# One loop in place of two, and a twelve-row product widened to 128 rows, in a graph-network layer

## The chip, the cores and the metric

One core of one Trainium2 chip runs the whole kernel. The metric is the device time of the kernel in microseconds (us), lower is better. A core has five engines that run their own instruction streams side by side and wait for each other through semaphores: TensorE (PE, with its weight loads PEld), VectorE (DVE), ScalarE (ACT), GpSimd (POOL) and SyncE (SP), which here only starts transfers.

## The reference

There are 50,000 nodes with 128 features and 50,000 edges, sorted by destination. `h` is `x`:

```python
msg_in = jnp.concatenate([h[src], h[dst], w[:, None]], axis=1)
msg = jax.nn.relu(msg_in @ W1 + b1) @ W2 + b2
agg = jax.ops.segment_max(msg, dst, num_segments=n)
deg = jax.ops.segment_sum(jnp.ones((dst.shape[0],), jnp.int32), dst, num_segments=n)
agg = jnp.where((deg > 0)[:, None], agg, jnp.zeros((), h.dtype))
upd_in = jnp.concatenate([h, agg], axis=1)
y = jax.nn.relu(upd_in @ U1 + c1) @ U2 + c2
out = _layernorm(x + y, axis=-1)
```

## The kernel before

Edges and nodes are cut into 98 chunks of 512 each (NC = 98, CH = 512, Q = 4 groups of 128). All products are float32, the large ones split into a high and a low part (`_hi`, `_lo`) that go through TensorE as fp32r products of 512 columns; transposes and the products with `u1a` and `u2` are plain float32 and take two passes, which the profile shows as two matmuls.

The edge stage computes the messages of one chunk of edges. GpSimd gathers the source rows with four indirect transfers (`gather`, L295), TensorE turns them (`turn_rows`, L862). The destination rows come from a window of 640 consecutive rows of `x`: VectorE builds 0/1 columns `pick` (`pick_columns`, L703) and the rest `window_lo` of the window (L707), and TensorE multiplies window and pick (`pick_rows`, L874). `layer_1` adds into `hid_ps` the product of the edge weight (L894: `w1c12` has 12 rows, three bf16 parts of the weight times three of the weight column, and three of the bias with ones) and six fp32r products of source and destination (L880 to L882). ScalarE and VectorE split the hidden layer (`hidden` L531, `hidden_rest` L694), `layer_2` multiplies it by W2, ScalarE adds the bias (`messages`, L537), VectorE takes a running maximum over edges of one destination (`run_maximum`, L718), TensorE turns it back (`turn_maxima`, L912), ScalarE copies it (`message_rows`, L545) and stores it to `msg_rows` in HBM (`store`, L550).

The node stage follows when all edge chunks are done but for a joint of six turns. It loads a window of 640 rows of `msg_rows` (`ewindow`, L421), picks the row that holds each node's maximum (`pick_ends`: DVE L752, PE L928; the window's rest is taken by GpSimd, `ewindow_rest`, L321), does the update layers (`update_1`: L936 and three fp32r products; `update_hidden`, L572; `update_2`, L944), adds `x` (`residual`, L759), turns the sums (`turn_sums`, L955), and normalises (`statistics` L765, `moments` L772, `deviation` L576, `factors` L777, `shifts` L781, `normalise` L584).

The order of the work on each engine is written by hand: a list of pairs (lag, step). In turn t the engine does, in the order of the list, each step for chunk t - lag. `pipelines` runs one loop with the edge list, a joint, and another loop with the node list. The PSUM banks are shared between the stages: `src_ps`, `hi_ps`, `lo_ps` and `hid_ps` serve both, `turn_sums` uses four banks in turn; `sum_T` is `max_T` and `agg_hi`, `agg_lo` are `src_hi`, `src_lo` under other names.

Of the kernel before, what the change touches and what calls it, by code (L numbers as in the profile page):

```python
# [5 lines left out]
def gnn_layer(nc, x, src, dst, edge_weight, W1, b1, W2, b2, U1, c1, U2, c2, src_cols, dst_near, dst_grid, dst_cols, next_cols, w_rows_in, x_cols, out):  # L6
# [24 lines left out]
    Q = 4  # L31
# [20 lines left out]
    CHECKS = CH + 7 * GRID + 7  # L52
# [5 lines left out]
    JOINT = 6  # L58
    FIRST_ROWS = 12
    assert STEP_AT_LEAST[-1] == CH and (2 * SLOTS - 1) * 160 * Q + WIN <= FIRST_ROWS * CH  # L60

# [7 lines left out]
    with ExitStack() as ctx:  # L69
# [27 lines left out]
        w1c12 = sb("w1c12", [12, D], BF16)  # L97
# [29 lines left out]
        w12 = sb("w12", [12, SLOTS, CH], BF16)  # L127
# [32 lines left out]
        sum_banks = (msg_ps, row_ps, small_ps, spare_ps)  # L160
# [49 lines left out]
        def turn(stages, t, turn_slot, tail):  # L210

            for lag, step in stages:
                c = t - lag
                if isinstance(t, int) and not 0 <= c < NC:
                    continue
                step(c, (turn_slot - lag) % SLOTS, tail if isinstance(c, int) and c == NC - 1 else P)

        def turns(eng, stages, first, end, tail, at):
# [4 lines left out]
            for t in range(first, head):  # L223
                turn(stages, t, t % SLOTS, tail)
            with eng.Fori(head, rest - SLOTS + 1, SLOTS) as t:
                for k in range(SLOTS):
                    turn(stages, t + k, k, tail)
            for t in range(rest, end):
                if t in at:
                    at[t]()  # L230
                turn(stages, t, t % SLOTS, tail)

        def pipelines(eng, edge_stages, node_stages, at):

            turns(eng, edge_stages, 0, NC, P, at)
            for i in range(JOINT):
                if NC + i in at:
                    at[NC + i]()
                turn(edge_stages, NC + i, (NC + i) % SLOTS, P)
                turn(node_stages, i, i % SLOTS, TAILP)  # L240
            turns(eng, node_stages, JOINT, NC + max(lag for lag, _ in node_stages), TAILP, {})

        def pipeline(eng, stages, tail):

            turns(eng, stages, 0, NC + max(lag for lag, _ in stages), tail, {})
# [33 lines left out]
        def _(pool):  # L279
# [24 lines left out]
            def windowed():  # L304
                for c in range(SLOTS, NC):
                    pool.wait_ge(s_turned, c - SLOTS + 1)
                    gather(c)
                    if c == 4 * SLOTS:
                        pool.wait_ge(s_found_idx, 1)
                        pool.wait_ge(s_dst_rows, 16)  # L310
                        pool.indirect_dma_start(out=found[:, :], out_offset=None, in_=dst_rows[:, :],
                                                in_offset=bass.IndirectOffsetOnAxis(ap=row_i[:, 0:1].bitcast(U32), axis=0)).then_inc(s_found, 16)

                def ewindow_rest(c, slot, parts):
                    pool.wait_ge(s_ehi, c + 1)
                    pool.nop(nofuse=True)
                    pool.wait_ge(s_epick, c + 1)
                    pool.nop(nofuse=True)
                    pool.wait_ge(s_epicked, c - 1) if later(c, 2) else pool.wait_ge(s_picked, NC)
                    pool.nop(nofuse=True)  # L320
                    pool.tensor_tensor(window_lo[:, slot % 2, :, :], ewindow[:, slot, :, 0:D],  # L321
                                       window_hi[:, slot, :, :].bitcast(F32), ALU.subtract).then_inc(s_elo, 1)

                pipeline(pool, [(1, ewindow_rest)], tail=TAILP)
# [24 lines left out]
        def _(sp):  # L349
# [29 lines left out]
            def windowed():  # L379
# [21 lines left out]
                def load_first_messages():  # L401
                    sp.wait_ge(s_beyond, 16)
                    for two in range(2):
                        sp.wait_ge(s_rows_out[two], 16 * FIRST_ROWS // 2)
                    sp.wait_ge(s_ebase, 1)
                    for c in range(SLOTS):
                        load_rows(c, c)

                def load_messages(c, slot, parts):
                    if not later(c, SLOTS):  # L410
                        return
                    if isinstance(c, int) and c == 2 * SLOTS:
                        for two in range(2):
                            sp.wait_ge(s_rows_out[two], 16 * (NC // 2))
                    sp.wait_ge(s_elo, c - SLOTS + 1)
                    sp.wait_ge(s_enode, c - SLOTS + 1)
                    load_rows(c, slot)

                def load_rows(c, slot):
# [8 lines left out]
                def store_out(c, slot, parts):  # L428
# [612 lines left out]
```

## Time and profile before

| | |
|---|---|
| time, median of 3 runs | 959.93 us (952.36 to 962.77) |
| profiled execution: its own time | 956.42 us |
| profiled execution: its span | 954.5 us, mean granted TensorE clock 0.996 of full speed |
| busy share of the span | PE 95%, PEld 74%, DVE 88%, ACT 81%, POOL 57% |
| transfers | 199.30 MB, mean 209 GB/s |

The span runs from the first to the last instruction. Matmuls are pipelined and their ends are modelled, so durations of neighbouring matmuls overlap; the distance from start to start is what one costs. A busy share is an average over stages with different limits.

### The profile page before, as it was taken

How to read it: one execution, taken by the hardware profiler on the slowest of the kernel's cores; microseconds unless marked ns; L12 is line 12 of the kernel's file. 1: busy time of each engine (PE TensorE's matmuls, PEld its weight loads, DVE VectorE, ACT ScalarE, POOL GpSimd, SP SyncE). 2: the span in 40 equal slices, each digit the busy share in tenths (PEclk: the TensorE clock that was granted, in tenths of full speed). 3: DMA queues.
4: the chain of work that ended last, by engine and by line, in shares of the span. 5: the costliest groups of instructions: out<-in, count | busy, mean ns of one | idle time of the engine just before them, and what ended most of it. 6: DMA issues, size and time to landing. Idle time of an engine off the chain costs nothing.

```text
span 954.5 us, 22238 instructions
## 1 busy us (share of the span) xinstructions
PE 907.3 (95%) x4808; PEld 703.6 (74%) x4808; DVE 842.7 (88%) x2698; ACT 769.5 (81%) x1577; POOL 542.9 (57%) x503
## 2 busy tenths in 40 slices
PE   0999999999999899999999899999999999999995
PEld 0788877777777787787777677777777777777774
DVE  7899899999999799999997888888888888888885
ACT  2578787777778677787777699999999999999997
POOL 7777777777777777777773333333333333333331
PEclk9999999999999999999999999999999999999999
DMA  8678878888878688878877477777777777777772
GB/s 256 160 220 228 222 223 232 218 224 221 228 213 227 194 229 230 224 214 232 230 213 209 142 200 206 199 210 204 201 207 207 200 203 211 199 205 208 204 202 96
DMA packets 216660, 199.30 MB, mean 209 GB/s; under 512 B 19134, under 2 KB 171898, under 8 KB 216628
## 3 DMA queue, kind: packets, MB, share of 16 engines
q1 hardware_dynamic: 187878, 145.03, 55.8%
q0 software_dynamic: 12624, 25.92, 12.0%
q10 hardware_dynamic: 16126, 28.01, 7.8%
q8 instruction: 10, 0.16, 0.1%
q14 instruction: 22, 0.18, 0.1%
HBM read 145.21 MB, written 53.67 MB: 208 GB/s over the span
## 4 chain that ended last, share of the span: by engine, by line
PE 52%; POOL 28%; issue 10%; DMA 6%; DVE 2%; ACT 1%; ACTq 0%; DVEq 0%
POOL src_rows L295 28%; PE src_ps L944 9%; PE hid_ps L936 9%; PE lo_ps L928 7%; PE hi_ps L928 6%; PE hid_ps L880 4%; DMA msg_rows<-max_rows 4%; PE hid_ps L882 3%; PE hid_ps L881 3%; DMA src_rows<-in_x_dram,src_idx 2%; PE lo_ps L874 1%; PE hi_ps L874 1%; PE small_ps L955 1%; PE msg_ps L955 1%; PE spare_ps L955 1%
## 5 line engine op out<-in xcount | busy, mean ns | idle before, releaser
L295 POOL DMA_INDIRECT src_rows<-in_x_dram,src_idx x392 | 387.5, 989 | 121.1 <-issue 117.7
L321 POOL TENSOR_TENSOR window_lo<-ewindow,window_hi 128x640 fp32r<-128x640 f32 x98 | 152.7, 1558 | 270.7 <-DVE pick L752 268.6
L703 DVE TENSOR_SCALAR pick<-place,win_row 128x284 fp32r<-128x284 f16 (+4 forms) x490 | 149.6, 370 | 4.5 <-issue 4.5
L874 PE MATMUL hi_ps<-pick,window_hi 128*128 128x284 f32 (+4 forms) x490 | 131.3, 287 | 9.4 <-DVE window_lo L707 9.1
L752 DVE TENSOR_SCALAR pick<-count,ewin_node 128x264 fp32r<-128x264 f16 (+4 forms) x490 | 139.3, 352 | 0.6 <-PE lo_ps L928 0.4
L718 DVE TENSOR_TENSOR_SCAN max_T<-restart,max_T,spare_ps 128x512 f32<-128x512 bf16 x97 | 123.6, 1274 | 14.8 <-ACT spare_ps L537 13.3
L531 ACT ACTIVATE hid_hi<-hid_ps 128x512 fp32r<-128x512 f32 x98 | 58.7, 599 | 93.1 <-PE hid_ps L882 92.9
L928 PE MATMUL hi_ps<-pick,window_hi 128*128 128x264 f32 (+4 forms) x490 | 128.7, 284 | 1.6 <-issue 1.6
L874 PE MATMUL lo_ps<-pick,window_lo 128*128 128x284 f32 (+4 forms) x490 | 128.7, 298 | 0.0
L928 PE MATMUL lo_ps<-pick,window_lo 128*128 128x264 f32 (+4 forms) x490 | 127.9, 294 | 0.0
L944 PE MATMUL src_ps<-hid_T,u 128*128 128x512 f32 x196 | 105.8, 621 | 1.7 <-DVE max_T L759 1.0
L874 PEld LDWEIGHTS hi_ps<-pick,window_hi 128*128 128x128 f32 x490 | 93.7, 191 | 15.3 <-DVE pick L703 9.5
L936 PE MATMUL hid_ps<-x_T,u1a 128*128 128x512 f32 x196 | 100.4, 594 | 0.0
L874 PEld LDWEIGHTS lo_ps<-pick,window_lo 128*128 128x128 f32 x490 | 93.8, 191 | 4.3
L928 PEld LDWEIGHTS hi_ps<-pick,window_hi 128*128 128x128 f32 x490 | 92.1, 188 | 6.3 <-issue 2.0
L928 PEld LDWEIGHTS lo_ps<-pick,window_lo 128*128 128x128 f32 x490 | 92.3, 188 | 4.4
L565 ACT ACTIVATE src_hi<-hi_ps 128x512 fp32r<-128x512 f32 x98 | 58.5, 597 | 33.8 <-PE lo_ps L928 33.8
L694 DVE SCALAR_TENSOR_TENSOR hid_lo<-hid_ps,hid_hi 128x512 fp32r<-128x512 f32 x98 | 67.3, 687 | 20.6 <-ACT hid_hi L531 19.5
L707 DVE TENSOR_TENSOR window_lo<-window,window_hi 128x640 fp32r<-128x640 f32 x98 | 79.7, 814 | 0.0
L511 ACT ACTIVATE window_hi<-window 128x640 fp32r<-128x640 f32 x98 | 71.4, 729 | 9.8 <-issue 9.8
L880 PE MATMUL hid_ps<-src_hi,u1b_hi 128*128 128x512 f32 x98 | 77.4, 789 | 0.8 <-ACT src_lo L566 0.8
L559 ACT ACTIVATE window_hi<-ewindow 128x640 fp32r<-128x640 f32 x98 | 74.6, 761 | 0.0
(133 smaller groups left out, 2110.3 us busy)
## 6 DMA issues: line engine op xcount, KB each, us to landing
ewindow<-msg_rows SPq DMA_DIRECT2D x98, 330.0 KB, 3.8
window<-in_x_dram SPq DMA_DIRECT2D x98, 320.0 KB
msg_rows<-max_rows ACTq DMA_DIRECT2D x98, 264.0 KB
x_T<-in_x_cols_dram SPq DMA_DIRECT2D x98, 256.0 KB, 3.2
out_dram<-out_rows SPq DMA_DIRECT2D x97, 256.0 KB, 3.3
place<-place_rows SPq DMA_DIRECT2D x98, 128.0 KB
restart<-restart_rows SPq DMA_DIRECT2D x98, 128.0 KB
src_rows<-in_x_dram,src_idx POOLq DMA_INDIRECT x392
```

The source lines that it names most:

```text
L295: pool.indirect_dma_start(out=src_rows[:, slot, q, :], out_offset=None, in_=x[:, :], in_offset=bass.IndirectOffsetOnAxis(ap=src_idx[:, c, ...
L321: pool.tensor_tensor(window_lo[:, slot % 2, :, :], ewindow[:, slot, :, 0:D], window_hi[:, slot, :, :].bitcast(F32), ALU.subtract).then_inc ...
L559: act.activation(window_hi[:, slot, :, :], ewindow[:, slot, :, 0:D], ACT.Copy).then_inc(s_ehi, 1)
L703: last = dve.tensor_scalar(pick[:, two, at], place[:, slot, first:end], win_row[:, tile:tile + 1], None, ALU.is_equal)
L707: dve.tensor_tensor(window_lo[:, two, :, :].rearrange(flat), window[:, slot, :, :].rearrange(flat), window_hi[:, two, :, :].rearrange(flat ...
L718: dve.tensor_tensor_scan(max_T[:, two, :], restart[:, slot, :], spare_ps[:, :], max_T[:, 1 - two, CH - 1:CH] if later(c, 1) else RESTART, ...
L752: last = dve.tensor_scalar(pick[:, two, at], count[:, first:end], ewin_node[:, two, tile:tile + 1], None, ALU.is_equal)
L874: last = pe.matmul(bank[:, first:end], part[:, two, tile, :], pick[:, two, at], start=(tile == 0), stop=(tile == 4))
L880: pe.matmul(bank, hi[:, :], in_hi, start=start, stop=False)
L928: last = pe.matmul(bank[:, first:end], part[:, place_of, tile, :], pick[:, two, at], start=(tile == 0), stop=(tile == 4))
L936: pe.matmul(hid_ps[:, :], u1a[:, :], x_T[:, slot, :], start=True, stop=False)
L944: pe.matmul(src_ps[:, :], u2[:, :], hid_T[:, slot % 2, :], start=True, stop=True).then_inc(s_y_mm, 1)
```

## The change

The two loops become one. In each turn every engine does the steps of one edge chunk and of the node chunk eight behind it, in one interleaved list; the loads run up to 14 turns apart. GpSimd gathers chunk t and then takes the rest of node window t - 9. As edge and node work now live side by side, `sum_T`, `agg_hi`, `agg_lo`, `ewindow_lo` and `epick` become tiles of their own, `turn_sums` has two banks in place of four, `turn_maxima` writes into `msg_ps`, and TensorE gets waits that hold an edge step until the node step before it has left a shared bank (and the other way round). The load of a node window waits for the stores of the edge rows that it may need. `normalise` is done in two halves. Besides, `w1c12` and `w12` get 128 rows (rows 12 to 127 of `w1c12` are zero, of `w12` one), so that L894 is a product over 128 rows. One more check of the input is made ahead of the choice between this path and the general one. The reads and results are the same.

```diff
-    JOINT = 6
-    FIRST_ROWS = 12
+    AHEAD = 2
-        w1c12 = sb("w1c12", [12, D], BF16)
+        w1c12 = sb("w1c12", [P, D], BF16)
-        w12 = sb("w12", [12, SLOTS, CH], BF16)
+        w12 = sb("w12", [P, SLOTS, CH], BF16)
-        sum_T = max_T
+        sum_T = sb("sum_T", [P, 2, CH], F32)
-        agg_hi, agg_lo = src_hi, src_lo
+        agg_hi, agg_lo = sb("agg_hi", [P, 2, CH], F32R), sb("agg_lo", [P, 2, CH], F32R)
+        ewindow_lo = sb("ewindow_lo", [P, 2, 5, D], F32R)
+        epick = sb("epick", [P, 2, PICKS], F32R)
-        sum_banks = (msg_ps, row_ps, small_ps, spare_ps)
+        sum_banks = (small_ps, row_ps)
...
+                for t in range(SLOTS, NC + 9):
+                    if t < NC:
+                        pool.wait_ge(s_turned, t - SLOTS + 1)
+                        gather(t)
+                    if t >= 9:
+                        ewindow_rest(t - 9, (t - 9) % SLOTS)
...
                 def load_messages(c, slot, parts):
+                    if not later(c, 1):
+                        sp.wait_ge(s_beyond, 16)
+                        sp.wait_ge(s_ebase, 1)
+                    for ahead in (AHEAD - 1, AHEAD):
+                        needed = min(c + ahead, NC - 2 + (slot + ahead) % 2) if isinstance(c, int) else c + ahead
+                        sp.wait_ge(s_rows_out[(slot + ahead) % 2], landed(needed, slot + ahead, 2))
+                        sp.nop(nofuse=True)
+                    if later(c, SLOTS):
+                        sp.wait_ge(s_elo, c - SLOTS + 1)
+                        sp.wait_ge(s_enode, c - SLOTS + 1)
...
-                pipelines(sp, [(0, load), (1, load_weights), (2, load_restarts)],
-                          [(0, load_messages), (1, load_x_columns), (8, store_out)], at={NC: load_first_messages})
+                pipeline(sp, [(0, load), (9, load_messages), (9, load_x_columns), (2, load_weights), (3, load_restarts), (14, store_out)], at={})
...
-                pipelines(act, [(4, messages), (1, src_columns), (2, hidden), (0, split_window), (1, dst_columns), (5, message_rows), (6, store)],
-                          [(3, agg_columns), (6, deviation), (7, normalise), (0, split_ewindow), (3, update_hidden)], at={})
+                pipeline(act, [(9, update_hidden), (10, deviation), (2, dst_columns), (3, messages), (10, normalise_first), (8, agg_columns),
+                               (7, split_ewindow), (2, hidden), (1, src_columns), (3, message_rows), (10, normalise_last), (0, split_window),
+                               (3, store)], at={})
...
+            dve.memset(w1c12[:, :], 0.0)
             dve.memset(w12[:, :, :], 1.0).then_inc(s_w_ones, 1)
...
-                pipelines(dve, [(4, run_maximum), (1, src_rest), (2, hidden_rest), (0, pick_columns), (5, node_column)],
-                          [(1, end_nodes), (6, factors), (1, pick_ends), (6, shifts), (4, residual), (5, statistics), (5, moments)],
-                          at={NC - 6: find_starts, NC - 4: keep_starts})
+                pipeline(dve, [(10, moments), (1, pick_columns), (10, factors), (1, window_rest), (10, shifts), (9, residual), (3, node_column),
+                               (7, end_nodes), (3, run_maximum), (7, pick_ends), (2, hidden_rest), (1, src_rest), (9, statistics)],
+                         at={3: find_starts, 5: keep_starts})
...
                 def turn_rows(c, slot, parts):
+                    if later(c, 8):
+                        pe.wait_ge(s_sum, c - 7)
                 def pick_rows(c, slot, parts):
+                    if later(c, 7):
+                        pe.wait_ge(s_agg_T, c - 6)
                 def layer_1(c, slot, parts):
+                    if later(c, 7):
+                        pe.wait_ge(s_upd, c - 6)
                 def layer_2(c, slot, parts):
-                        pe.wait_ge(s_msg, c)
+                        pe.wait_ge(s_rows, c)
                 def pick_ends(c, slot, parts):
+                    pe.wait_ge(s_dst_T, edges_through(c + 7))
                 def update_1(c, slot, parts):
-                    pe.wait_ge(s_upd, c) if later(c, 1) else pe.wait_ge(s_hid, NC)
+                    pe.wait_ge(s_hid, edges_through(c + 7))
+                    if later(c, 1):
+                        pe.wait_ge(s_upd, c)
                 def update_2(c, slot, parts):
+                    pe.wait_ge(s_src_lo, edges_through(c + 8))
...
-                pipelines(pe, [(2, layer_1), (1, pick_rows), (5, turn_maxima), (3, layer_2), (0, turn_rows)],
-                          [(4, update_2), (5, turn_sums), (3, update_1), (2, pick_ends)], at={NC - 5: turn_starts})
+                pipeline(pe, [(2, pick_rows), (9, update_2), (3, layer_2), (8, pick_ends), (2, layer_1), (1, turn_rows), (3, turn_maxima),
+                              (9, turn_sums), (8, update_1)], at={4: turn_starts})
```

## Rows read from the trace of the kernel before

**Rows 1.** The page's busy time of each engine over the span

```profile
PE 907.3 (95%) x4808; PEld 703.6 (74%) x4808; DVE 842.7 (88%) x2698; ACT 769.5 (81%) x1577; POOL 542.9 (57%) x503
```

**Rows 2.** Windows, edge and node stretch: us, PE, PEld, DVE, ACT, POOL busy, clock, DMA

```profile
26.00:528.00 502.00, 490.08 (x2733) 394.85 (x2733) 462.56 (x981) 383.69 (x684) 372.98 (x379) 1.00 0.80 219
528.00:943.00 415.00, 412.59 (x2056) 306.01 (x2056) 356.50 (x1639) 374.22 (x864) 151.19 (x98) 1.00 0.71 198
```

**Rows 3.** Groups by line, GpSimd: busy us, mean ns | idle before, what ended it

```profile
L295 POOL DMA_INDIRECT src_rows<-in_x_dram,src_idx x392 | 387.5, 989 | 121.1 <-issue 117.7 <-DMA src_idx<-in_src_cols_dram 1.9 <-PE src_ps L862 1.5
L321 POOL TENSOR_TENSOR window_lo<-ewindow,window_hi 128x640 fp32r<-128x640 f32 x98 | 152.7, 1558 | 270.7 <-DVE pick L752 268.6 <-ACT window_hi L559 2.1
```

**Rows 4.** Timeline, TensorE and its weight loads, one edge turn: start, us

```profile
299.63 0.39 PE L894 MATMUL hid_ps<-w,w1c 12*128 12x512 bf16 x1
299.95 0.50 PE L880 MATMUL hid_ps<-src_hi,w1a_hi 128*128 128x512 f32 x1
300.28 0.40 PE L881 MATMUL hid_ps<-src_hi,w1a_lo 128*128 128x512 f32 x1
...
301.45 0.29 PE L874 MATMUL hi_ps<-pick,window_hi 128*128 128x284 f32 x1
...
302.72 0.73 PE L912 MATMUL row_ps<-ident,max_T 128*128 128x128 f32 x4
303.21 0.48 PE L880 MATMUL msg_ps<-hid_hi,w_hi 128*128 128x512 f32 x1
...
303.99 0.60 PE L862 MATMUL src_ps<-ident,src_rows 128*128 128x128 f32 x4
304.52 0.38 PE L894 MATMUL hid_ps<-w,w1c 12*128 12x512 bf16 x1
...
304.83 0.19 PEld L880 LDWEIGHTS hid_ps<-src_hi,w1a_hi 128*128 128x128 f32 x1 [0.23 <-issue]
```

**Rows 5.** Chain that ended last, one node turn: start, us to the next

```profile
927.01 0.90 PE src_ps L944 x2
927.92 0.47 PE msg_ps L955 x4
928.39 0.86 PE hid_ps L936 x2
929.25 0.23 PE hid_ps L880
...
929.94 0.12 PE hi_ps L928
```

**Rows 6.** Timeline, from layer 1 to the split hidden layer

```profile
306.10 0.39 PE L882 MATMUL hid_ps<-dst_lo,w1b_hi 128*128 128x512 f32 x1
...
306.53 0.60 ACT L531 ACTIVATE hid_hi<-hid_ps 128x512 fp32r<-128x512 f32 x1 [0.96 <-PE hid_ps L882]
...
307.16 0.69 DVE L694 SCALAR_TENSOR_TENSOR hid_lo<-hid_ps,hid_hi 128x512 fp32r<-128x512 f32 x1
```

**Rows 7.** Timeline, VectorE in an edge turn

```profile
303.09 1.41 DVE L703 TENSOR_SCALAR pick<-place,win_row 128x284 fp32r<-128x284 f16 x5
304.42 0.81 DVE L707 TENSOR_TENSOR window_lo<-window,window_hi 128x640 fp32r<-128x640 f32 x1
...
305.23 1.27 DVE L718 TENSOR_TENSOR_SCAN max_T<-restart,max_T,spare_ps 128x512 f32<-128x512 bf16 x1
```

**Rows 8.** Chain that ended last, the first window product and the end

```profile
26.02 0.58 PE hi_ps L874
...
942.56 0.70 ACT hid_T L572
...
943.30 1.14 PE src_ps L944 x2
```

**Rows 9.** A store in the chain that ended last; the load's median to landing

```profile
112.22 5.08 DMA msg_rows<-max_rows
```

```profile
ewindow<-msg_rows SPq DMA_DIRECT2D x98, 330.0 KB, 3.8
```

More of the change, by code:

```diff
@@ L51, in gnn_layer @@
     STEP_AT_MOST = (264, 364)
-    CHECKS = CH + 7 * GRID + 7
+    CHECKS = CH + 7 * GRID + 8
+    AHEAD = 2
+    assert CH + WIN <= (AHEAD + 1) * CH
     DE = D + 4
@@ L208, in gnn_layer, with pipeline @@
         block = ctx.enter_context(nc.Block())
[L210 to L218, printed above, removed]
+        def pipeline(eng, stages, at):
             depth = max(lag for lag, _ in stages)
@@ L222, in turns, with turn @@
             rest = head + (NC - SLOTS - head) // SLOTS * SLOTS
-            for t in range(first, head):
-                turn(stages, t, t % SLOTS, tail)
+            def turn(t, turn_slot):
+                for lag, step in stages:
+                    c = t - lag
+                    if isinstance(t, int) and not 0 <= c < NC:
+                        continue
+                    step(c, (turn_slot - lag) % SLOTS, TAILP if isinstance(c, int) and c == NC - 1 else P)
+            for t in range(head):
+                if t in at:
+                    at[t]()
+                turn(t, t % SLOTS)
             with eng.Fori(head, rest - SLOTS + 1, SLOTS) as t:
                 for k in range(SLOTS):
[L227 to L245, printed above, removed]
+                    turn(t + k, k)
+            for t in range(rest, NC + depth):
+                turn(t, t % SLOTS)
         def tiles(eng, step):
@@ L304, in windowed, with ewindow_rest @@
             def windowed():
[L305 to L314, printed above, removed]
+                pool.wait_ge(s_found_idx, 1)
+                pool.wait_ge(s_dst_rows, 16)
+                pool.indirect_dma_start(out=found[:, :], out_offset=None, in_=dst_rows[:, :],
+                                        in_offset=bass.IndirectOffsetOnAxis(ap=row_i[:, 0:1].bitcast(U32), axis=0)).then_inc(s_found, 16)
+                def ewindow_rest(c, slot):
+                    two = slot % 2
+                    pool.nop(nofuse=True)
                     pool.wait_ge(s_ehi, c + 1)
@@ L577, in deviation, with normalise, normalise_first @@
                                    bias=eps[0:parts, 0:1]).then_inc(s_std, 1)
-                def normalise(c, slot, parts):
+                def normalise(c, slot, parts, quarters):
+                    for q in quarters:
+                        last = act.activation(out_rows[0:parts, slot, q, :], sum_banks[slot % 2][0:parts, q * D:(q + 1) * D], ACT.Identity,
+                                              bias=shift[0:parts, slot, q:q + 1], scale=rstd[0:parts, slot, q:q + 1])
+                    return last
+                def normalise_first(c, slot, parts):
                     act.wait_ge(s_rstd, c + 1)
@@ L704, in pick_columns, with window_rest @@
                     last.then_inc(s_pick, 1)
+                def window_rest(c, slot, parts):
+                    two = slot % 2
                     dve.wait_ge(s_hi, c + 1)
@@ L749, in pick_ends @@
                     dve.wait_ge(s_enode, c + 1)
-                    dve.wait_ge(s_epicked, c - 1) if later(c, 2) else dve.wait_ge(s_picked, NC)
+                    if later(c, 2):
+                        dve.wait_ge(s_epicked, c - 1)
                     for tile, first, end, at in banded(EBANDS):
-                        last = dve.tensor_scalar(pick[:, two, at], count[:, first:end], ewin_node[:, two, tile:tile + 1], None, ALU.is_equal)
+                        last = dve.tensor_scalar(epick[:, two, at], count[:, first:end], ewin_node[:, two, tile:tile + 1], None, ALU.is_equal)
                     last.then_inc(s_epick, 1)
@@ L764, in statistics @@
                     for q in range(Q):
-                        last = dve.bn_stats(stats[0:parts, slot, q, :], sum_banks[slot][0:parts, q * D:(q + 1) * D])
+                        last = dve.bn_stats(stats[0:parts, slot, q, :], sum_banks[slot % 2][0:parts, q * D:(q + 1) * D])
                     last.then_inc(s_moments, 1)
```

73 lines of the change are left out of this document (26 added, 47 removed).

## The prediction

> **What bounds the kernel now.** I read the page's busy line first [rows 1]: TensorE shows 95%, but its ends are modelled, so this doesn't say that it is the limit everywhere. The windows of the two stretches tell more [rows 2]. Both run at the full clock (1.00, the 2.4 GHz level). The edge stretch takes 502.0 us for 98 chunks, 5.12 us each; the node stretch 415.0 us, 4.23 us each. Before, between and behind them lie 26.0 us of setting up and 11.5 us of last chunk.
>
> In the edge stretch the limit is GpSimd. Its groups [rows 3] show 392 gathers of 0.989 us, with 121.1 us of idle time before them, of which 117.7 us ended by nothing but issue, 0.30 us each, and only 1.5 us by TensorE. So a chunk costs 4 x (0.99 + 0.30) = 5.16 us there. TensorE's own turn, read from start to start in the timeline where no wait lies in it [rows 4], is 304.52 - 299.63 = 4.89 us. The difference, 5.12 - 4.89 = 0.23 us a chunk, is TensorE waiting for gathered rows: 23 us in all.
>
> In the node stretch the limit is TensorE: the chain of waits stays on it, `update_2` 0.90, `turn_sums` 0.47, L936 0.86, three products of 0.23, and the ten pick products, which take 302.72 - 301.45 = 1.27 in the edge stage too: 4.19 us [rows 4, 5]. GpSimd idles there: 270.7 us before its 98 subtractions [rows 3].
>
> **Change 1, one loop.** A joint turn has the work of both: TensorE 4.89 + 4.19 = 9.08 us; GpSimd 5.16 + 1.56 and some 0.3 of waits = 7.0 us; ScalarE busy (383.7 + 374.2)/98 = 7.7 us; VectorE (462.6 + 356.5)/98 = 8.4 us, both by recorded durations, which overlap a little [rows 2, 3]. So GpSimd is out of the way, and with it the 0.23 us; TensorE is the limit, VectorE next.
>
> TensorE's order also changes which kind of work follows which. Four transposes cost 0.53 before L894, 0.49 before `layer_2`, 0.47 in the node stage; now twelve stand in a row ahead of L936. At 0.47 each that is 1.41 for 1.49, a gain of 0.08. The first product of `layer_2` cost 303.99 - 303.21 - 2 x 0.23 = 0.32 behind transposes; it now follows `update_2` as L880 follows L936, at 0.23: another 0.08 or 0.09 [rows 4, 5].
>
> **Change 2, 128 rows.** L894 costs 299.95 - 299.63 = 0.32, and the product behind it 300.28 - 299.95 = 0.33, where its like elsewhere cost 0.23. The weight load of that product starts only at 304.83, 0.31 behind L894's start, when L894 has streamed through, and 0.23 us after the load before it [rows 4, 5]. With 128 rows I take both at the common 0.235: a gain of 0.18 us. No row shows a 128-row bf16 product. The ends are 0 (the delay comes from bf16 next to fp32r, and stays) and 0.24 (0.06 more for the transposes ahead, already counted in the 0.08). Above nothing there is no reason for a loss, as fp32r products over 128 rows stream 512 columns in 0.23. I take 0.18 since the other kind of switch, fp32 to fp32r with 128 rows on both sides, costs nothing visible at L936 to L880 [rows 5]. The Trainium skill, TensorEngine Tiling (Array Packing), section Key Properties, says that a change of tiling mode drains TensorE. By that rule the delay goes with the rows; the late weight load agrees, but the trace has no case that parts rows from type.
>
> So TensorE alone would take 9.08 - 0.08 - 0.08 - 0.18 = 8.74 us a turn.
>
> **The wait that comes in.** `update_1` writes the bank `hid_ps` that `layer_1` filled a few steps earlier in the same turn; it waits for `hidden` on ScalarE and `hidden_rest` on VectorE. From the start of layer 1's last product it is 0.43 to ScalarE, 0.63 to VectorE's start, 0.69 for it [rows 6] and 0.04 to TensorE (942.56 + 0.70 to 943.30) [rows 8]: 1.79 us. TensorE meanwhile has that product (0.235) and twelve transposes (1.41): 1.65. It waits 0.14 us, and behind it on TensorE is queued the whole next turn.
>
> Are both engines free by then? I walk the turn from the start of `pick_rows` at 0. TensorE: `pick_rows` to 1.27, `update_2` 2.17, `layer_2` 2.88, `pick_ends` 4.15, `layer_1` 5.80, transposes 7.20, wait, `update_1` from 7.34 to 8.89. ScalarE: `update_hidden` and `deviation` to 1.1, `dst_columns` 1.5 to 2.6 (before `pick_ends` needs it, 2.88), `messages` 3.1 to 3.7, half of `normalise`, `agg_columns` from 4.4, `split_ewindow` to 6.0, and `hidden` wanted at 6.0: no slack. VectorE: `run_maximum` from 3.8 to 5.0 (1.27), `pick_ends` (1.41) to 6.3, `hidden_rest` wanted at 6.6 [rows 7]: 0.3 slack. VectorE then has `src_rest` and `statistics` to 8.6, `moments`, `pick_columns` and `window_rest` of the next turn to about 2.7 in it, `residual` and the small ones to 3.7: 0.1 before the messages come. It is tight in three places, so I add 0.06 for turns in which one of them is late: 8.95 us a turn, bounds 8.75 (no wait at all) and 9.25 (no gain from the rows, 0.18 more, and 0.12 of waits).
>
> The other new waits have more room. The node window c needs the stores up to c + 2. A store takes 5.08 us and the window's load 3.8 [rows 9]; with the issue 9.3 us. `store` of chunk t - 3 is the last step of ScalarE's turn t, and the window built on it is wanted 3.5 us into turn t + 2, 12.4 us later. The load of edge windows that stands behind this wait on SP is wanted two turns later still. GpSimd's gather stands behind its subtraction: it starts it at 6.6, ends at 8.2, gathers until 4.3 in the next turn, for rows wanted almost two turns on. The DMA share goes from 0.80 and 0.71 [rows 2] to about 0.80. Tiles of their own cost nothing. Setting up gets a memset, a column of checks and the early index gather on GpSimd: about 0.5 us.
>
> **The ends of the loop.** Eight edge chunks lead: the first six turns with a window product are edge alone, at 5.1 us (GpSimd again, or the round `layer_2`, `messages`, maximum, turn, copy), 31 us. The first node window waits for its stores and load in such short turns: 3 us once. 92 turns are joint. The last six are nodes alone, in which `update_2` has no edge step ahead of it to cover `update_hidden` (0.70 + 0.24): 4.2 + 0.95, 31 us. The last chunk's way to the end is as before, 12 us.
>
> Sum: 26.5 + 31 + 3 + 92 x 8.95 (823.4) + 31 + 12 = 927 us of span, against 954.5. With the 1.9 us around the span it is 929 beside 956.4; the median of the runs before was 3.5 above its profiled one, and I put half of that on: 931.
>
> **The rivals.** All move the 92 turns, so 0.1 us a turn is 9.2 us.
> (a) The gain of the rows isn't there: +0.18, or 17 us: 948. For: nothing in the trace parts type from rows. Against: the late weight load.
> (b) TensorE doesn't wait, and more switches vanish: 8.7 a turn: 908.
> (c) VectorE becomes the clock, slower than before. Its recorded work is 8.36 us a pair, and today it idles (502.0 - 462.6 + 415.0 - 356.5)/98 = 1.00 us a pair [rows 2]. If the new fixed order keeps that idle time, since it comes from dependences (a wait for `messages`, one for `hidden`, one for `turn_sums`), a turn takes 9.36 and the time is 931 + 92 x 0.41 = 969. It decides for slower from 9.3 a turn, that is from 0.9 us of waits on VectorE. Against: much of today's idle time is slack under GpSimd's and TensorE's limits, and my walk finds 0.1 to 0.5 us of waits. Between it and the forecast, with 0.75 us of waits, lie 9.1 a turn and 945.
> (d) VectorE and GpSimd get in each other's way. `window_rest` reads two tiles of SBUF for 0.81 us [rows 7], GpSimd's subtraction too for 1.56 [rows 3]; today they run in different stretches. If one blocked the other for its whole length each turn, VectorE would take 8.36 + 0.3 + 1.56 = 10.2: 1046. Against: by my walk they stand at 2.0 to 2.7 and 6.6 to 8.2 of a turn. The Trainium skill, SBUF — State Buffer, section SBUF: two separate sides, states such an exclusive lock for these two kinds of instruction; it speaks against this change, and no run here has the two side by side.
>
> **How the numbers follow.** Forecast (8.85 to 9.05 a turn, 922 to 940): 0.50. (b) 0.11. (a) 0.13. Between forecast and (c), 940 to 950: 0.14. (c) 0.09. (d) 0.03. The range 908 to 952 leaves out (c), (d) and the far end of (b) and (a), under 2 in 10. 1% is about what a measurement of this kernel can tell from no change, here 950 and 970. Faster than 950: 0.50 + 0.11 + 0.12 and most of (a), 0.08: 0.81. Slower: half of (c) and (d): 0.07. The same: 0.12.
>
> **What the profile would show.** The idle time of TensorE before L862 with the gathers as releaser gone; GpSimd waiting for L752 in each turn; starts of L894, L880 and L881 0.235 apart, with the weight load ahead; a steady turn near 8.95 us; a small wait of L936 for `hidden_rest`. Wrong would be: L880 still 0.33 long, VectorE in the chain of waits through the loop, GpSimd's subtraction or `window_rest` longer than today, or SP waiting for the stores with ScalarE idle before `split_ewindow`.

## The result and the profile after

The changed kernel takes 946.99 us (median of 8 runs, 945.05 to 949.65) where the kernel before takes 958.27 in the runs beside it: a ratio of 0.989, 95% interval 0.986 to 0.991. It is 1.1% faster; 3% was forecast (931 us; the profiled span is 945.1 us, where the sum came to 927).

The page of the changed kernel, busy time of each engine over the span, which answers to [rows 1]:

```profile
PE 893.5 (95%) x4759; PEld 706.5 (75%) x4808; DVE 831.5 (88%) x2700; ACT 770.6 (82%) x1577; POOL 558.6 (59%) x503
```

The windows of its three stretches (columns as in [rows 2]): edge chunks alone, joint turns, and nodes alone with the last chunk's way out.

```profile
27.07:64.96 37.89, 30.32 (x159) 25.05 (x163) 28.92 (x66) 21.95 (x39) 27.14 (x25) 0.97 0.74 208
64.96:900.30 835.34, 830.42 (x4454) 660.32 (x4498) 757.18 (x2468) 715.23 (x1461) 504.32 (x445) 1.00 0.72 216
900.30:945.10 44.80, 30.53 (x140) 19.85 (x139) 25.53 (x111) 28.56 (x66) 7.69 (x5) 0.94 0.34 111
```

92 joint turns in 835.3 us are 9.08 each, where the two stretches before took 5.12 and 4.23 for a pair, 9.35. Around them lie 27.1, 37.9 and 44.8 us. GpSimd's groups of the changed kernel (columns as in [rows 3]):

```profile
L282 POOL DMA_INDIRECT src_rows<-in_x_dram,src_idx x392 | 403.7, 1030 | 109.4 <-issue 98.3
...
L307 POOL TENSOR_TENSOR ewindow_lo<-ewindow,window_hi 128x640 fp32r<-128x640 f32 x98 | 152.2, 1553 | 261.9 <-DVE epick L745 242.2
```

GpSimd now waits once a turn, for `pick_ends` on VectorE, and no gather is waited for any more. One joint turn of the changed kernel on TensorE, in the timeline (start, us; the last row is `update_1`, the next writer of `hid_ps`), which answers to [rows 4, 5]:

```profile
511.08 0.29 PE L870 MATMUL hi_ps<-pick,window_hi 128*128 128x284 f32 x1
...
512.35 1.09 PE L946 MATMUL src_ps<-hid_T,u 128*128 128x512 f32 x2
512.87 0.79 PE L876 MATMUL msg_ps<-hid_hi,w_hi 128*128 128x512 f32 x1
513.50 0.39 PE L877 MATMUL msg_ps<-hid_hi,w_lo 128*128 128x512 f32 x1
...
513.96 0.29 PE L927 MATMUL hi_ps<-epick,window_hi 128*128 128x264 f32 x1
...
515.23 0.39 PE L891 MATMUL hid_ps<-w,w1c 128*128 128x512 bf16 x1
515.26 0.58 PE L876 MATMUL hid_ps<-src_hi,w1a_hi 128*128 128x512 f32 x1
515.68 0.40 PE L877 MATMUL hid_ps<-src_hi,w1a_lo 128*128 128x512 f32 x1
...
516.62 0.39 PE L878 MATMUL hid_ps<-dst_lo,w1b_hi 128*128 128x512 f32 x1
516.85 0.60 PE L857 MATMUL src_ps<-ident,src_rows 128*128 128x128 f32 x4
517.28 0.64 PE L907 MATMUL msg_ps<-ident,max_T 128*128 128x128 f32 x4
517.76 0.65 PE L953 MATMUL small_ps<-ident,sum_T 128*128 128x128 f32 x4
518.42 1.12 PE L937 MATMUL hid_ps<-x_T,u1a 128*128 128x512 f32 x2
```

The widened product and the one behind it take 515.68 - 515.23 = 0.45 us (0.65 before). `layer_1` ends 516.85 - 511.08 = 5.77 us into the turn, the walk of the prediction had 5.80. The last four transposes would end at 517.76 + 0.48 = 518.24; L937 starts at 518.42, 0.18 later. In the turn before, L937 at 509.42 and the second product behind it at 510.61 lie 1.19 apart, where 0.86 + 0.23 = 1.09 was to be had [rows 5]. The weight load of L937 starts together with it here and not ahead of it:

```profile
518.42 0.30 PEld L937 LDWEIGHTS hid_ps<-x_T,u1a 128*128 128x128 f32 x2 [0.20 <-DVE hid_lo L683]
```

What TensorE waited for, in the timeline of ScalarE and VectorE, as in [rows 6]:

```profile
517.05 0.60 ACT L512 ACTIVATE hid_hi<-hid_ps 128x512 fp32r<-128x512 f32 x1
```

```profile
517.68 0.69 DVE L683 SCALAR_TENSOR_TENSOR hid_lo<-hid_ps,hid_hi 128x512 fp32r<-128x512 f32 x1 [0.23 <-ACT hid_hi L512]
```

That is the chain of the forecast: from 516.62 to 518.42 it takes 1.80 us, 1.79 was forecast. Most turns take 9.02 us, and one in four, the one at the end of the loop body, 9.20.

The waits of the changed kernel (engine, line, what for: us in total, times, longest) name that one too:

```profile
PEld hid_ps L937 <- DVE hid_lo L683: 15.7, 73, 0.7
```

At the start the first node window is late. Chain that ended last, start and us: the store, then the load; VectorE's and ScalarE's waits for it were 4.4 us each.

```profile
50.95 4.03 DMA msg_rows<-max_rows
...
55.76 6.89 DMA ewindow<-msg_rows
```

TensorE stands for 4.74 us meanwhile, and then its granted clock is at the lower of its two levels (0.50 of full speed, 1.2 GHz) for a while; L877 to L878 is 0.43 us there, where it is 0.23 else. Timeline, and the window (columns as in [rows 2]):

```profile
64.18 1.13 PE L907 MATMUL msg_ps<-ident,max_T 128*128 128x128 f32 x4 [4.74 <-DVE max_T L710]
```

```profile
62.90:69.70 6.80, 5.52 (x21) 4.87 (x22) 6.63 (x16) 4.40 (x8) 3.66 (x3) 0.50 0.65 203
```

The first joint turn, from 64.96, takes 10.50 us, though `update_2` and `turn_sums` have no chunk in it yet.

At the end, with nodes alone, turns take 5.46 us: `update_2` waits for `update_hidden`.

```profile
914.17 1.13 PE L946 MATMUL src_ps<-hid_T,u 128*128 128x512 f32 x2 [0.94 <-ACT hid_T L551]
```

### The profile page after: what moved, and what is told of

The parts are those of the page before. It is cut to its first block, busy times and chain, and to the rows that moved or that the text cites. A ratio compares the mean times of both kernels' runs of the same rounds, so it can differ in the third digit from the quotient of the medians.

```text
span 945.1 us, 21889 instructions
## 1 busy us (share of the span) xinstructions
PE 893.5 (95%) x4759; PEld 706.5 (75%) x4808; DVE 831.5 (88%) x2700; ACT 770.6 (82%) x1577; POOL 558.6 (59%) x503
## 4 chain that ended last, share of the span: by engine, by line
PE 90%; DVE 3%; ACT 2%; issue 2%; DMA 2%; DVEq 0%; SPq 0%; ACTq 0%
PE hid_ps L937 11%; PE src_ps L946 10%; PE hid_ps L876 8%; PE hid_ps L877 7%; PE hid_ps L878 7%; PE lo_ps L870 7%; PE lo_ps L927 7%; PE hi_ps L927 6%; PE hi_ps L870 6%; PE msg_ps L907 5%; PE src_ps L857 4%; PE row_ps L953 2%; PE small_ps L953 2%; PE msg_ps L877 2%; PE msg_ps L878 2%; PE msg_ps L876 2%
## 5 line engine op out<-in xcount | busy, mean ns | idle before, releaser
L307 POOL TENSOR_TENSOR ewindow_lo<-ewindow,window_hi 128x640 fp32r<-128x640 f32 x98 | 152.2, 1553 | 261.9 <-DVE epick L745 242.2
L745 DVE TENSOR_SCALAR epick<-count,ewin_node 128x264 fp32r<-128x264 f16 (+4 forms) x490 | 137.4, 348 | 0.1
L927 PE MATMUL hi_ps<-epick,window_hi 128*128 128x264 f32 (+4 forms) x490 | 131.7, 291 | 0.7 <-ACT dst_lo L506 0.7
L927 PE MATMUL lo_ps<-epick,ewindow_lo 128*128 128x264 f32 (+4 forms) x490 | 127.4, 293 | 0.0
L937 PE MATMUL hid_ps<-x_T,u1a 128*128 128x512 f32 x196 | 109.6, 641 | 4.3 <-DVE hid_lo L683 1.0
L927 PEld LDWEIGHTS hi_ps<-epick,window_hi 128*128 128x128 f32 x490 | 92.3, 188 | 18.9 <-issue 18.9
L870 PEld LDWEIGHTS hi_ps<-pick,window_hi 128*128 128x128 f32 x490 | 93.9, 192 | 14.4 <-DVE pick L692 10.3
L870 PEld LDWEIGHTS lo_ps<-pick,window_lo 128*128 128x128 f32 x490 | 93.9, 192 | 3.9
L927 PEld LDWEIGHTS lo_ps<-epick,ewindow_lo 128*128 128x128 f32 x490 | 92.6, 189 | 1.2 <-issue 1.2
L752 DVE SCALAR_TENSOR_TENSOR sum_T<-src_ps,c_col,x_T 128x512 f32<-128x512 f32 x98 | 73.4, 749 | 10.6 <-PE src_ps L946 6.6
L560 ACT ACTIVATE out_rows<-small_ps,shift,rstd 128x128 f32<-128x128 f32 x196 | 78.9, 461 | 1.3 <-DVE shift L774 1.3
```

The source lines that it names most:

```text
L307: pool.tensor_tensor(ewindow_lo[:, two, :, :], ewindow[:, slot, :, 0:D], window_hi[:, 2 + two, :, :].bitcast(F32), ALU.subtract).then_inc( ...
L745: last = dve.tensor_scalar(epick[:, two, at], count[:, first:end], ewin_node[:, two, tile:tile + 1], None, ALU.is_equal)
L870: last = pe.matmul(bank[:, first:end], part[:, two, tile, :], pick[:, two, at], start=(tile == 0), stop=(tile == 4))
L927: last = pe.matmul(bank[:, first:end], part[:, place_of, tile, :], epick[:, two, at], start=(tile == 0), stop=(tile == 4))
L937: pe.matmul(hid_ps[:, :], u1a[:, :], x_T[:, slot, :], start=True, stop=False)
```

## The experiments

"A turn" below is the mean over 60 turns from the start of the first product of `pick_rows` to the next, from the 21st on: 9.06 in the changed kernel. Spans of profiled executions are compared with 945.1 (changed) and 954.5 (before).

### The product at 12 rows in the changed kernel

```diff
-        w1c12 = sb("w1c12", [P, D], BF16)
+        w1c12 = sb("w1c12", [12, D], BF16)
-        w12 = sb("w12", [P, SLOTS, CH], BF16)
+        w12 = sb("w12", [12, SLOTS, CH], BF16)
```

> The changed kernel with the edge weight's product back at 12 rows, nothing else. The changed kernel's trace has 0.45 us for that product and the next, the kernel before 0.65. If the rows are what costs (theory A), L891 to the second product behind it is 0.65 again and TensorE, which is the limit, gives it back in each of 92 joint turns: about 0.2 x 92 = 18 us slower than the changed kernel, at 964 to 966, so that the widening is the whole gain and the one loop alone none. Rival B: the two were cheap because of the new neighbours in TensorE's list and not of the rows: no difference, 947.

Measured: 973.15 us, ratio to the kernel before 1.017 (1.012 to 1.022); span 970.3, a turn 9.34. The timeline of TensorE, and its weight load:

```profile
509.85 0.39 PE L891 MATMUL hid_ps<-w,w1c 12*128 12x512 bf16 x1
510.17 0.50 PE L876 MATMUL hid_ps<-src_hi,w1a_hi 128*128 128x512 f32 x1
510.50 0.40 PE L877 MATMUL hid_ps<-src_hi,w1a_lo 128*128 128x512 f32 x1
```

```profile
510.17 0.18 PEld L876 LDWEIGHTS hid_ps<-src_hi,w1a_hi 128*128 128x128 f32 x1 [0.23 <-issue]
```

The 0.65 us are back, and the products of `pick_ends` ahead of L891 take 1.35 in place of 1.27: 0.28 us a turn in all. At 128 rows the weight load of L876 starts beside L891, and not when it is done:

```profile
515.23 0.20 PEld L876 LDWEIGHTS hid_ps<-src_hi,w1a_hi 128*128 128x128 f32 x1
```

Theory A holds, at a higher price than expected. With this order of the list, the one loop alone makes the kernel slower.

### The product at 128 rows in the kernel before

```diff
-        w1c12 = sb("w1c12", [12, D], BF16)
+        w1c12 = sb("w1c12", [P, D], BF16)
-        w12 = sb("w12", [12, SLOTS, CH], BF16)
+        w12 = sb("w12", [P, SLOTS, CH], BF16)
+            dve.memset(w1c12[:, :], 0.0)
```

> The kernel before with only the product widened to 128 rows. Its edge stage goes at GpSimd's pace (5.16 us of gathers a chunk against 4.89 of TensorE). If that is so, TensorE gets 0.2 us a turn faster and only waits longer for gathered rows: within 2 us of the kernel before. Rival: TensorE and GpSimd limit the edge stage by turns, so that some of the 0.2 us is had: 5 to 10 us faster.

Measured: 964.84 us, ratio 1.007 (1.004 to 1.010); span 966.0. The edge turn without a wait fell from 4.89 to 4.59 us, 0.30 less, but the mean edge turn rose from 5.11 to 5.23. Neither expectation had 6 us slower. The timeline shows a long wait for rows, in the same window TensorE is busy for 26 us less than in [rows 2], and a gather takes 1.016 us against 0.989 [rows 3].

```profile
303.59 0.65 PE L863 MATMUL src_ps<-ident,src_rows 128*128 128x128 f32 x4
...
310.81 0.66 PE L863 MATMUL src_ps<-ident,src_rows 128*128 128x128 f32 x4 [2.27 <-DMA src_rows<-in_x_dram,src_idx]
```

```profile
26.00:528.00 502.00, 464.12 (x2692) 395.26 (x2693) 453.41 (x968) 377.10 (x671) 382.25 (x378) 0.99 0.77 215
```

```profile
L295 POOL DMA_INDIRECT src_rows<-in_x_dram,src_idx x392 | 398.1, 1016 | 121.3 <-issue 117.9 <-DMA src_idx<-in_src_cols_dram 2.2 <-PE src_ps L863 1.2
```

As GpSimd sets the pace, the faster TensorE only waits more. Behind the wait of 2.27 us its granted clock is near the lower level too:

```profile
311.30:314.60 3.30, 3.30 (x12) 2.70 (x10) 0.69 (x1) 0.88 (x2) 2.39 (x4) 0.53 0.82 202
```

That isn't the loss, since gathers wait for TensorE for 1.2 us in all. The loss is that they get 0.027 us longer (11 us over 392), and they don't all do so. By the two timelines, the 122 gathers that overlap `window_rest` on VectorE (L708) by more than 0.1 us take 1.12 us in the mean, the others 0.95; in the kernel before it is 111, at 1.07, and the others again 0.95. So some 8 of the 11 us lie in gathers that meet `window_rest`, as this one:

```profile
303.63 0.82 DVE L708 TENSOR_TENSOR window_lo<-window,window_hi 128x640 fp32r<-128x640 f32 x1
304.04 1.24 POOL L295 DMA_INDIRECT src_rows<-in_x_dram,src_idx  x1 [0.30 <-issue]
```

No edit tested that it is the meeting that lengthens them. So each half of the change alone is a loss in these two orders, and the two together gain: the widening pays only where TensorE is the limit.

### The product at 64 rows

The same edit with `[64, D]` and `[64, SLOTS, CH]`.

> The changed kernel with the edge weight's product over 64 rows, one look. If the cost at 12 rows comes from a switch between an array used over 32 rows and one used over all 128 (theory A), 64 rows is a third such way and costs the same: 0.65 us for the product and the next, 9.34 a turn, about 972. Rival: what counts is how few rows are filled, and 64 costs half as much, or nothing: 9.06 to 9.2 a turn.

Measured: 972.86 us, one run; span 971.0, a turn 9.34, the same as at 12 rows.

```profile
501.15 0.39 PE L891 MATMUL hid_ps<-w,w1c 64*128 64x512 bf16 x1
501.47 0.50 PE L876 MATMUL hid_ps<-src_hi,w1a_hi 128*128 128x512 f32 x1
501.80 0.39 PE L877 MATMUL hid_ps<-src_hi,w1a_lo 128*128 128x512 f32 x1
```

What counts is whether all 128 rows are used, not how many are filled, nor the type, which is bf16 in all three. The rule of the Trainium skill that the prediction named (TensorEngine Tiling (Array Packing), Key Properties: a change of tiling mode drains TensorE) agrees with this.

### layer_1 ahead of pick_ends

```diff
-                pipeline(pe, [(2, pick_rows), (9, update_2), (3, layer_2), (8, pick_ends), (2, layer_1), (1, turn_rows), (3, turn_maxima),
+                pipeline(pe, [(2, pick_rows), (9, update_2), (3, layer_2), (2, layer_1), (8, pick_ends), (1, turn_rows), (3, turn_maxima),
-                pipeline(act, [(9, update_hidden), (10, deviation), (2, dst_columns), (3, messages), (10, normalise_first), (8, agg_columns),
-                               (7, split_ewindow), (2, hidden), (1, src_columns), ...
+                pipeline(act, [(9, update_hidden), (10, deviation), (2, dst_columns), (3, messages), (10, normalise_first), (2, hidden),
+                               (7, split_ewindow), (8, agg_columns), (1, src_columns), ...
```

> The changed kernel with layer_1 ahead of pick_ends in TensorE's list, and hidden and split_ewindow ahead of agg_columns in ScalarE's. The hidden layer then has 1.27 us more before update_1 wants its bank. Theory W: the miss of the forecast lies in the wait before L937 (0.2 to 0.3 us) and the slower start behind it (0.1): both go, a joint turn falls from 9.08 to 8.75 us, and the time by 92 x 0.33 = 30 us to about 917. Theory V: VectorE (8.3 us busy a turn, waits besides) is nearly the limit itself: a turn falls to 8.95 at most, 935. A cost of the edit: ScalarE's turn ends later, so that update_2 may wait 0.1 us for update_hidden: 9 us.

Measured: 924.98 us, ratio 0.967 (0.962 to 0.971); span 921.7, a turn 8.86: 8.77 in most, 9.10 in one of four. TensorE in the timeline:

```profile
513.08 0.65 PE L953 MATMUL row_ps<-ident,sum_T 128*128 128x128 f32 x4
513.57 1.02 PE L937 MATMUL hid_ps<-x_T,u1a 128*128 128x512 f32 x2
...
514.66 0.40 PE L877 MATMUL hid_ps<-agg_hi,u1b_lo 128*128 128x512 f32 x1
```

Its weight load now starts 0.12 us ahead of it:

```profile
513.45 0.31 PEld L937 LDWEIGHTS hid_ps<-x_T,u1a 128*128 128x128 f32 x2
```

L937 follows its transposes after 0.49 us without a wait, and the second product behind it comes after 1.09. Both parts of the cost are gone, 0.25 us in most turns: theory W. Its 917 us was missed by 8, as one turn in four takes 9.10. The forecast's 8.74 us for TensorE without waits is met within 0.03. The window of this run from 400 to 600 us shows TensorE busy for 199.95 us of 200 and VectorE for 185.70: VectorE has room, but little.

```profile
400.00:600.00 200.00, 199.95 (x1107) 160.53 (x1106) 185.70 (x613) 177.02 (x362) 123.13 (x114) 1.00 0.75 226
```

### layer_2 ahead of update_2 as well

```diff
-(9, update_2), (3, layer_2), (2, layer_1)
+(3, layer_2), (9, update_2), (2, layer_1)
```

> As the one before, and layer_2 ahead of update_2 in TensorE's list, which gives update_hidden 0.7 us more and messages an earlier start. Theory W: the last 0.1 us of waiting goes, 8.7 us a turn, about 910. Theory V: no gain over the one before, since VectorE waits longer for update_2 ahead of its residual.

Measured: 931.21 us, ratio 0.974 (0.969 to 0.978); span 928.8, a turn 8.93. Slower than the one before by 0.7%, which neither theory gave. L937 to the second product behind it takes 1.20 again, and `layer_2`'s first product 0.30 in place of 0.25; no wait stands ahead of either. The weight load of L937 again starts only with it:

```profile
509.12 0.30 PEld L937 LDWEIGHTS hid_ps<-x_T,u1a 128*128 128x128 f32 x2
```

So the 0.10 us of the pair goes with the weight load and not with the wait. In the changed kernel and in this run the load isn't ahead in 92 of 98 cases, and the pair takes 1.19 to 1.20 there; in the run before it is ahead in 74 (1.11 in the mean, 1.19 in the other 24). Why the load isn't ahead in this order stays open.

### layer_1 ahead of pick_ends, at 12 rows

> The kernel with layer_1 ahead of pick_ends, with the edge weight's product back at 12 rows. It tells what the one loop is worth alone once the wait before update_1 is gone. Rows cost 0.28 us a turn in the changed kernel (9.34 against 9.06). If the costs add, 8.86 + 0.28 = 9.14 a turn, 925 + 26 = 951: the one loop alone is then a gain of 0.8% on the kernel before, the two ramps included. Rival: TensorE has slack in the new order, behind VectorE, and the rows cost less, 0.1 us a turn: 934.

Measured: 946.57 us, ratio 0.988 (0.985 to 0.991); span 944.4, a turn 9.06. The rows cost 0.20 us a turn here and 22 us in all, between the two expectations and nearer the first. In three turns of four they cost 0.27 (9.05 for 8.78), as in the changed kernel; the turn at the end of the loop body takes 9.12 for 9.11. With the better order the one loop alone is a gain of 1.2%; the widening adds 2.1 points to it.

### A longer loop body and an early table load

The kernel with `layer_1` ahead of `pick_ends`, and:

```diff
-            with eng.Fori(head, rest - SLOTS + 1, SLOTS) as t:
-                for k in range(SLOTS):
-                    turn(t + k, k)
+            with eng.Fori(head, rest - step_of + 1, step_of) as t:    # step_of = 2 * SLOTS
+                for k in range(step_of):
+                    turn(t + k, k % SLOTS)
...
+            act.activation(std[:, 0, 0:1], eps[:, 0:1], ACT.Sqrt, bias=eps[:, 0:1])    # in the setting up
```

> The kernel with layer_1 ahead of pick_ends, its loop body lengthened from four turns to eight, and one square root on ScalarE in the setting up, so that the table load of 1.28 us comes there. In the run before one turn in four took 9.10 us in place of 8.77. If that is the jump at the end of the body (theory J), it is now one in eight: 10 turns times 0.33 is 3 us less. Rival: it comes from something with a period of four turns (the four slots): nothing changes. The turn in which the first deviation falls, 9.17 in that run, becomes 8.8, which only the profile can show. Together about 921.

Measured: 943.34 us, ratio 0.985 (0.982 to 0.989); span 941.3, 18 us slower by the medians than with four turns. Seven turns in eight take 8.78 us, and the one at the jump 11.6 to 11.9. The waits and the DMA queues of this run:

```profile
DVE mean_var L768 <- issue: 23.2, 9, 3.1
```

```profile
q14 instruction: 73, 0.60, 0.2%
```

The same row of the changed kernel:

```profile
q14 instruction: 28, 0.23, 0.1%
```

At each of the eight jumps back VectorE stands for 2.6 to 3.1 us at its first instruction with nothing to wait for that the profile shows, while instruction transfers rise from 28 to 73. From 205 to 745 us there are 42 of them, in the run with four turns 3, and three of VectorE's waits (within 352.0 to 355.3 us, 425.7 to 428.6, 498.8 to 501.8) have one each. That fits code that is fetched again at each jump. The jump is what costs (theory J), as the dear turn moved from every fourth to every eighth, and a longer body makes it dearer, not rarer. The turn with the first deviation fell from 9.17 to 8.79.

> The kernel with layer_1 ahead of pick_ends and the square root's table loaded in the setting up, the loop body of four turns as in the changed kernel. The long body was what cost 2.9 us at each jump; without it the time is 925 again, less 0.4 us for the table: 921 to 925. Rival: the early table load itself made the long body's run slow: 935 or more.

This is the same without the longer body. Measured: 925.02 us, ratio 0.965 (0.963 to 0.967); a turn 8.86. The body was the cause, and the early table is worth nothing that can be measured. This order, with or without it, is the fastest version found.

### window_rest beside GpSimd's subtraction

```diff
-                pipeline(dve, [(10, moments), (1, pick_columns), (10, factors), (1, window_rest), (10, shifts), ...
-                               (7, end_nodes), (3, run_maximum), (7, pick_ends), (2, hidden_rest), (1, src_rest), ...
+                pipeline(dve, [(10, moments), (1, pick_columns), (10, factors), (10, shifts), ...
+                               (7, end_nodes), (3, run_maximum), (7, pick_ends), (2, hidden_rest), (1, window_rest), (1, src_rest), ...
```

> The changed kernel with window_rest moved behind hidden_rest in VectorE's list, so that it falls on GpSimd's subtraction (one look). If two such instructions shut each other out, window_rest takes up to 0.8 us longer than its 0.80 or GpSimd's 1.55 grows by as much, and a turn may reach 9.5 us. If not, both keep their durations and the turn stays at 9.06 to 9.1.

Measured: 1264.86 us, one run; span 1263.0. GpSimd and VectorE in the timeline:

```profile
522.83 1.54 POOL L307 TENSOR_TENSOR ewindow_lo<-ewindow,window_hi 128x640 fp32r<-128x640 f32 x1 [5.83 <-DVE epick L745]
```

```profile
523.14 1.92 DVE L699 TENSOR_TENSOR window_lo<-window,window_hi 128x640 fp32r<-128x640 f32 x1
```

and one of this run's waits:

```profile
DVE ewin_node L736 <- DMA ewindow<-msg_rows: 245.6, 89, 5.9
```

`window_rest`, 0.79 us in the changed kernel, takes 1.92 and ends at 525.06, 0.69 behind GpSimd's end at 524.37: by these times it waits for the whole of it and then runs. But VectorE's wait for the node window, 2.8 us a turn, was in no expectation. The load of that window stands on SyncE's queue behind the load of an edge window, which waits for `window_rest`, now 10.1 us into its turn in the median where it was at 1.5. SyncE's wait for it is 622 us in all, 302 in the changed kernel:

```profile
SPq L354 <- DVE window_lo L699: 622.1, 94, 8.5
```

The next run has the loads of the node window first:

```diff
-pipeline(sp, [(0, load), (9, load_messages), (9, load_x_columns), (2, load_weights), ...
+pipeline(sp, [(9, load_messages), (9, load_x_columns), (0, load), (2, load_weights), ...
```

> One look. As the run with window_rest behind hidden_rest, but SyncE issues the loads of the node window ahead of the load of the edge window, which waits for window_rest. There window_rest took 1.91 us in place of 0.80 and VectorE waited 2.8 us a turn for the node window. If the second comes only from that order on SyncE's queue, it goes, and what is left is the lock: VectorE 8.4 + 1.1 us a turn, 9.5 to 9.9 us, some 985 to 1020. Rival: the long wait comes from the lock too: still 12 us a turn.

Measured: 987.23 us, one run; span 985.3, a turn 9.47. VectorE's wait for the window is gone from the list, and the two instructions still shut each other out: `window_rest` starts 0.61 us into the subtraction and ends 0.68 behind its end.

```profile
503.25 1.55 POOL L307 TENSOR_TENSOR ewindow_lo<-ewindow,window_hi 128x640 fp32r<-128x640 f32 x1 [2.61 <-DVE epick L745]
```

```profile
503.86 1.62 DVE L699 TENSOR_TENSOR window_lo<-window,window_hi 128x640 fp32r<-128x640 f32 x1
```

So the queue behind a wait on SyncE cost 278 us (with the lower clock in it: the mean granted clock of that run is 0.913, here 0.995), and the new place of `window_rest` 40. The 40 are not the lock alone: the edge turns ahead of the first subtraction already take 6.1 us for 5.1, and no run parts the lock from the later start.

### Nodes twelve turns behind the edges

Every node step, wait and load is four turns later, as `(13, update_2)` for `(9, update_2)` and `edges_through(c + 11)` for `edges_through(c + 7)`.

> The changed kernel with the node chunk twelve behind the edge chunk in place of eight (every node step four turns later). Theory R: part of the missing gain lies in the turns at both ends in which only one chunk is at work, 5.07 us for edges alone and 5.46 us for nodes alone, 10.5 together where a joint turn takes 9.06: four more of each cost 4 x 1.5 = 6 us, less the wait of the first node window (4.8 us in the changed kernel), which has time enough now. So 0 to 2 us slower, six edge turns of 5.1 us and then ten in all without a long one. Rival: the wait of the first window is not that of its load, and stays: 6 us slower, 953.

Measured: 951.1 us, ratio 0.993 (0.991 to 0.995), where the changed kernel has 0.989; span 946.6, 1.5 us more, a turn 9.06. The ten edge turns take 55.2 us; the last of them, which waits for the first node window, 7.41 where the sixth in the changed kernel took 9.86 and an undisturbed one takes 5.07. Half of that wait is left over. In the chain that ended last, the load now goes out behind the load of an edge window on SyncE's queue (L354), which itself went out when `window_rest` was done, at 71.9 us:

```profile
74.72 4.74 DMA ewindow<-msg_rows
```

The span agrees with theory R (0 to 2 us slower); the medians, each against the kernel before in its own runs, put it 4 us slower, between R and its rival.

## Why the prediction was right or wrong

What bounds the kernel, read from [rows 2, 3, 4], was right: the wait for gathered rows went, TensorE is the limit of the joint turn, and the walk of one turn came true within 0.1 us on three engines (`layer_1` ends at 5.77 for 5.80, the maximum starts at 3.78 for 3.8, `hidden` at 5.97 for 6.0). The direction and the range held. The size did not: of 27.5 us forecast in the span, 9.4 came. The step that failed is the sum: the joint turn above all (11.9 of the 18.2 us), and the two ends, were priced too low, in these terms:

- The joint turn, 8.95 forecast, measured 9.08 over 92: 11.9 of the missing 18.2 us. TensorE without waits is 8.74 as forecast (9.02 less 0.28). The wait before `update_1` was taken at 0.14, and 0.06 were added for all late turns; it is 0.18, and the pair behind it takes 0.10 more, as its weight load isn't ahead of it, a cost that the sum left out. Moving `layer_1` took both away, and with them 23 us. The rest is the jump at the end of the loop body, 0.18 us in one turn of four (0.06 in the node stage before, 4.26 for 4.20, which the sum left out); and the first and the third joint turn, 10.50 and 9.91 for 9.02. The first runs in part at the lower clock behind the wait for the first node window, which no term had; the third has ScalarE's table load.
- The lead of six edge turns, forecast 34, measured 37.9: `find_starts` on VectorE stretched one turn to 7.2 us, and the first node window made the last 9.86. The price of the window's load was the median 3.8 of [rows 9]; this one took 6.89.
- The six turns of nodes alone, forecast 31, measured 34.8, and 2.0 less behind them (10.0 for 12). The wait for `update_hidden` was priced right (0.95 forecast, 0.94 measured). But the first of the six still has `layer_2` and the maximum of the last edge chunk and takes 7.47 (from 901.24 to 908.71, start of `update_2` to start); the next four take 5.46 for 5.15, with slower starts behind the wait.
- The widening, forecast 0.18 with an upper end of 0.24, is worth 0.28, outside my bounds: 0.08 of it lies on the products ahead of L891, which I had put into the gain of the order. That one was 0.06 for the 0.16 forecast, so that their sum, 0.34, came out right by two errors.

Rival (a), that the gain of the rows is not there, is refuted, and so is its time, 948, for the one loop without that gain: it took 973. That TensorE's part of the joint turn came out as forecast was luck, as the order gained less and the rows more than it said. Each part alone is a loss (973 and 965): in the kernel before TensorE is not the limit where the product stands, and in the one loop without the widening TensorE's turn is as long (9.34) as the two apart (9.35), with the turns at both ends on top. Rival (c), VectorE as the clock: not so, it had room for a turn of 8.77. Rival (d): where the two instructions meet, `window_rest` waits, and a turn takes 0.4 us more; the changed kernel escapes by the order of its list, with `window_rest` 1.5 to 2.5 us into the turn and the subtraction from 6.6.

## What to carry to other kernels

When two loops become one, price three things before the gain: the turns at both ends in which only one half runs, the bank that both halves use in one turn (walk from its last writer through every engine that empties it to the next writer, and put the two as far apart in the list as they go), and what stands in order behind each wait on the queue that issues loads. A wait of several us on TensorE can cost more than itself: look at the granted clock behind it. A faster instruction is worth nothing in a stage that another engine paces, so try both parts of a change apart and together. A loop body is cheap to jump back in only as long as each engine's code for it is not fetched again.

## What the runs showed of the hardware

- A bf16 product over 12 or over 64 rows among products over 128 costs 0.2 us more with its successor, and 0.08 on the products ahead; over 128 rows, those added with zero weights, the two take 0.45, no more than two fp32r products (9.34, 9.34 and 9.06 us a turn).
- A VectorE subtraction with two inputs in SBUF that meets one on GpSimd waits for its end: 1.92 and 1.62 us for 0.79, and GpSimd's stays at 1.54 and 1.55. The Trainium skill, SBUF — State Buffer, section SBUF: two separate sides, states this lock; the runs agree.
- A body of eight turns cost 2.8 to 3.1 us at each jump, with VectorE at its first instruction and instruction transfers up from 28 to 73; a body of four cost 0.07 (12 rows, `layer_1` first), 0.18 (the changed kernel) and 0.33 (`layer_1` first).
- A pair of plain float32 products and the fp32r product behind it take 1.19 us from start to start where the pair's weight load starts with it, after a wait or without one, and 1.09 to 1.10 where the load starts 0.12 us ahead.
- TensorE's granted clock was 0.50 (the 1.2 GHz level) from 62.9 to 69.7 us around the end of an idle stretch of 4.74 us, and 0.53 from 311.3 to 314.6 behind one of 2.27; the same products then came 0.43 us apart for 0.23.
- An indirect gather of 128 rows takes 0.95 us, and 1.07 to 1.12 in the mean where it overlaps VectorE's subtraction of two SBUF tiles.
